# A first self-attention divided one batch late, its memory rounds on two bank pairs, and expert constants formed in the sorting gap

**Profile.** How to read it: one execution, slowest core, us unless ns; L and a number is a source line. 1 busy time by engine, 2 the same in 40 slices (tenths; PEclk the granted TensorE clock), 3 DMA queues, 4 the chain that set the end, 5 groups by cost and what they waited for, 6 DMA issues and landing times.

```text
span 1211.7 us, 18802 instructions
## 1 busy us (share of the span) xinstructions
PE 1022.9 (84%) x7354; PEld 634.3 (52%) x7354; DVE 568.9 (47%) x1164; ACT 374.2 (31%) x764; POOL 184.7 (15%) x220
## 2 busy tenths in 40 slices
PE   6977769999836999997876299988868999999995
PEld 3754433333326989993435256866745344444442
DVE  2767687778250000112429867635654233333334
ACT  3443235566502333330236635323322000000000
POOL 5010000000041000005002673005000011111110
PEclk9888686789867999999686799998968899999998
DMA  8000000000353545533000020203010402222201
GB/s 313 2 1 1 1 1 1 2 1 1 115 216 117 177 168 184 174 127 113 1 1 1 12 59 2 88 2 125 2 44 19 101 1 80 80 79 83 76 1 35
DMA packets 29595, 78.97 MB, mean 65 GB/s; under 512 B 6901, under 2 KB 20221, under 8 KB 24133
## 3 DMA queue, kind: packets, MB, share of 16 engines
q1 hardware_dynamic: 27972, 73.58, 18.0%
q0 software_dynamic: 1536, 4.20, 1.1%
HBM read 67.24 MB, written 10.52 MB: 64 GB/s over the span
## 4 chain that ended last, share of the span: by engine, by line
PE 40%; DVE 7%; POOL 2%; ACT 2%; issue 1%; DVEq 0%; POOLq 0%; ACTq 0%
PE psum L1473 8%; PE psum L1477 3%; PE psum L1239 3%; PE psum L1461 2%; PE psum L1503 2%; PE psum L1507 2%; PE psum L1439 2%; PE psum L1396 1%; PE psum L1454 1%; PE psum L1498 1%; PE psum L1127 1%; PE psum L1133 1%; PE psum L1346 1%; PE psum L1523 1%; PE psum L1209 1%
## 5 line engine op out<-in xcount | busy, mean ns | idle before, releaser
L1473 PE MATMUL psum<-arena 128*128 128x512 f32 (+1 forms) x192 | 93.6, 625 | 0.5 <-DVE arena L2442 0.5
L2029 DVE TENSOR_REDUCE arena<-psum 128x2 f32<-128x512 f32 x128 | 82.7, 688 | 22.7 <-PE psum L919 20.3
L1054 PE MATMUL psum<-arena 128*128 128x128 f32 x736 | 89.3, 281 | 2.7 <-DMA arena<-in_w 2.3
L1904 ACT ACTIVATE arena<-psum 128x512 f32<-128x512 f32 (+1 forms) x32 | 19.0, 593 | 227.3 <-PE psum L1477 227.3
L1054 PEld LDWEIGHTS psum<-arena 128*128 128x128 f32 x736 | 86.2, 196 | 5.0 <-DMA arena<-in_w 4.0
L1724 ACT ACTIVATE arena<-psum,arena 128x128 f32<-128x128 f32 x184 | 52.3, 368 | 110.2 <-PE psum L1054 110.2
L2165 DVE COPY arena<-psum 128x256 f32<-128x256 f32 x23 | 9.7, 425 | 160.0 <-PE psum L1042 160.0
L1066 PE MATMUL psum<-arena 128*128 x368 | 83.1, 380 | 0.0
L729 POOL TENSOR_TENSOR arena<-arena 128x512 f32<-128x512 f32 (+1 forms) x32 | 40.4, 1264 | 256.3 <-ACT arena L1904 256.3
L1700 ACT ACTIVATE arena<-psum 128x1024 f32<-128x1024 f32 x64 | 65.4, 1024 | 40.5 <-PE psum L941 37.7
L1066 PEld LDWEIGHTS psum<-arena 128*128 128x128 f32 x368 | 68.4, 191 | 8.2
(11 more groups left out here) (341 smaller groups left out, 1918.5 us busy)
## 6 DMA issues: line engine op xcount, KB each, us to landing
arena<-in_w SPq DMA_DIRECT2D x31, 1024.0 KB, 5.1
arena<-in_experts SPq DMA_DIRECT2D x8, 1248.0 KB, 5.9
arena<-mixed SPq DMA_DIRECT2D x16, 256.0 KB
arena<-mixed SPq DMA_DIRECT2D x8, 512.0 KB
sorted<-arena SPq DMA_DIRECT2D x1, 2944.0 KB, 17.9
arena<-sorted SPq DMA_DIRECT2D x23, 128.0 KB, 5.0
returned<-arena SPq DMA_DIRECT2D x23, 128.0 KB, 1.7
arena<-in_ctx SPq DMA_DIRECT2D x2, 1024.0 KB, 6.8
```

The lines of the kernel that those rows point to most:

```text
L1054: last = pe.matmul(bank(n)[:, i * P:(i + 1) * P], w1_tile[:, r % 2, k, features], xst[:, r % 2, k, :], start=(k == 0), stop=(k == KC - 1))
L1473: pe.matmul(out, e[w][:, k, :], xe6[:, half, k, :], start=(k == 0), stop=False)
L2029: ax_max.by(dve.tensor_reduce(nmx[:, b % 2, :, h], bank(u % 2).rearrange("p (t s) -> p t s", t=2), AX.X, ALU.max, negate=True))
```

**Starting point.**

| what | value |
|---|---|
| time, median of 3 runs | 1224.31 us (1207.39 to 1693.59) |
| profiled execution, its own time | 1213.48 us |
| its span in the profile | 1211.7 us |
| mean granted TensorE clock | 0.879 |
| busy: PE, DVE, ACT, POOL | 1022.9, 568.9, 374.2, 184.7 us |
| first half of x turned from | 5.87 us |
| second half of x turned from (PE idle 5.24 us before it, for that DMA) | 13.46 us |
| loop over batches, from the first turn_scores0 to the first turned tile of the next stage's input | 74.69 to 147.29 us |
| 72 to 142 us: busy PE, DVE, ACT; granted clock | 53.68, 48.61, 24.57 us; 0.82 |
| 344 to 373 us: busy PE, DVE, POOL; granted clock | 2.25, 9.18, 17.05 us; 0.50 |
| 547 to 586 us: busy PE, DVE, POOL; granted clock | 29.81, 16.22, 15.87 us; 0.84 |

**Reference program.**

```python
def _L0_attn_ref(x, Wq, Wk, Wv, memory, memory_norm, memory_weight):
    ...                                            # N_QUERY 4, N_HEAD 8, D_HEAD 8
    scores = jnp.einsum('bsqhd,bthd->bqhst', qh, kh) * scale
    probs = jax.nn.softmax(scores, axis=-1)
    a_dot = jnp.einsum('bqhst,bthd->bsqhd', probs, vh)
    sigma_q = jax.nn.elu(q.reshape(b, s, N_QUERY, D_KV))
    a_mem = sigma_q @ memory / (sigma_q @ memory_norm)
    w = jax.nn.sigmoid(memory_weight)
    out = a_dot * (1.0 - w) + a_mem * w
...
def _L0_ffn_ref(x, rw1, rw2, w1, b1, w2, b2):
    ...                                            # 8 experts, TOP_K = 2
    for e in range(E):
        Ye = _gelu(x @ w1[e] + b1[e]) @ w2[e] + b2[e]
        Ce = _gelu(b1[e]) @ w2[e] + b2[e]          # the expert's constant
        for k in range(TOP_K):
            mask = idx[..., k] == e
            active = jnp.any(mask).astype(x.dtype)
            term = jnp.where(mask[..., None], Ye, Ce)
            out = out + active * wgt[..., k:k + 1] * term
...
x = _layernorm(x + _L0_attn_ref(x, ...), axis=-1)
x = _layernorm(x + _L0_xattn_ref(x, ctx_2048, ...), axis=-1)
x = _layernorm(x + _L0_ffn_ref(x, ...), axis=-1)
```

**Patch.** In the first attention, the second half of x is fetched ahead of the cross-attention's weights, context and constants. The projection of values moves into units 6 and 7, elu into unit 7. The bias of the cross-attention's values is no longer added to them: its product with wo is added to bo once (output_bias_x, bo_x), and ScalarE copies the values out in eight instructions. The scores of batch 0 come ahead of the memory rounds, which alternate between banks 2, 3 and banks 6, 7, and whose division VectorE now does (memory_out0). finish0 for a pair comes one softmax later. In the feed-forward part the constants of experts 5 to 0 are formed as their weights arrive, ahead of the row tiles, the eight products with wct go with the row turns 1 to 8, VectorE adds them there, and the statistics of the layer norm follow each group of gathered rows.

```diff
@@ -530,12 +532,12 @@
             halves = a["x"].rearrange("(n j p) d -> n p j d", p=P, n=2)
             sp.dma_start(x[:, 0:NT // 2, :], halves[0]).then_inc(loaded["x"].sem, 16)
             sp.dma_start(w_a0, a["w_attn0"]).then_inc(loaded["w_attn0"].sem, 16)
+            sp.dma_start(x[:, NT // 2:NT, :], halves[1]).then_inc(loaded["x_late"].sem, 16)
             late = columns(PACKS["consts"][:[n for n, _, _ in PACKS["consts"]].index("selmax")])
             sp.dma_start(w_x0, a["w_xattn0"]).then_inc(loaded["w_xattn0"].sem, 16)
             sp.dma_start(ctok, a["ctx"].rearrange("(j p) d -> p j d", p=P)).then_inc(loaded["ctx"].sem, 16)
             sp.dma_start(con[:, P:late], a["consts"][:, P:late]).then_inc(loaded["consts"].sem, 16)
-            sp.dma_start(x[:, NT // 2:NT, :], halves[1]).then_inc(loaded["x_late"].sem, 16)
-            sp.dma_start(con[:, late:], a["consts"][:, late:]).then_inc(loaded["consts"].sem, 16)
+            sp.dma_start(con[:, late:], a["consts"][:, late:]).then_inc(loaded["consts_late"].sem, 16)
...
@@ -764,17 +766,17 @@
                                      start=(k == 0), stop=(k == KC - 1))
                 q_ps.by(last)
 
-            def project_v0():
-                pe.wait_ge(q_sb.sem, 6)
-                for b in range(B):
+            def project_v0(i):
+                if i == 0:
+                    pe.wait_ge(q_sb.sem, 6)
+                for b in range(8 * i, 8 * i + 8):
                     for r in range(2):
                         for k in range(KC):
-                            last = pe.matmul(bank(2 + b // 8)[64 * r:64 * r + 64, (b % 8) * 32:(b % 8 + 1) * 32],
+                            last = pe.matmul(bank(2 + i)[64 * r:64 * r + 64, (b % 8) * 32:(b % 8 + 1) * 32],
                                              xt[:, k, b * S:(b + 1) * S],
                                              a0["wv"][:, k, :].rearrange("p (q r c) -> p q r c", r=2, c=DH0)[:, :, r, :],
                                              start=(k == 0), stop=(k == KC - 1))
-                    if b % 8 == 7:
-                        v_ps.by(last)
+                v_ps.by(last)
 
             def project(u):
...
@@ -808,17 +810,19 @@
                                          start=True, stop=True)
                     rep_ps.by(last)
 
+            def output_bias_x():
+                pe.wait_ge(pj_sb.sem, NT)
+                for h in range(2):
+                    last = pe.matmul(bank(0)[S * h:S * h + S, 0:1], x0["wo"][0:S, :], x0["bv"][0:S, :], start=True, stop=True)
+                vx_ps.by(last)
+
             def values_in_x(j):
-                if j == 0:
-                    pe.wait_ge(st_ready.sem, 2 * NT)
                 for p in range(2):
-                    if j >= 2:
-                        pe.wait_ge(vx_sb.sem, 2 * (j - 2) + p + 1)
                     for sc in range(2):
-                        last = pe.matmul(bank(4 + 2 * (j % 2) + p)[:, sc * S:(sc + 1) * S],
-                                         ctok[64 * p:64 * p + 64, j, sc * P:(sc + 1) * P],
+                        at = j % 4 * P + sc * S
+                        last = pe.matmul(bank(4 + 2 * (j // 4) + p)[:, at:at + S], ctok[64 * p:64 * p + 64, j, sc * P:(sc + 1) * P],
                                          x0["wv"][64 * p:64 * p + 64, :], start=True, stop=True)
-                    vx_ps.by(last)
+                vx_ps.by(last)
 
             def scores0(b):
...
@@ -841,7 +845,7 @@
                     for e in range(2):
                         rows = slice(64 * e, 64 * e + 64)
                         at = (j % 2) * 130 + pair * 65
-                        last = pe.matmul(bank(4 + 2 * (j // 2 % 2) + e)[:, at:at + 65], sig0[rows, pair, j * P:(j + 1) * P],
+                        last = pe.matmul(bank(2 + 4 * (j // 2 % 2) + e)[:, at:at + 65], sig0[rows, pair, j * P:(j + 1) * P],
                                          a0["mem"][rows, :], start=True, stop=True, tile_position=(64 * e, 0),
                                          skip_group_check=True)
                 mem_ps.by(last)
@@ -860,6 +864,8 @@
 
             def values0(b):
                 pe.wait_ge(pt0_ready.sem, b + 1)
+                if b == 0:
+                    pe.wait_ge(mem_read.sem, NT)
                 if b >= 1:
                     pe.wait_ge(ov0_sb.sem, b)
                 for q in range(4):
@@ -885,18 +891,30 @@
                     rotate(u - 1)
                 if u >= 2:
                     replicate(u - 2)
-            project_v0()
-            for j in range(NT):
+                if 6 <= u < NT:
+                    project_v0(u - 6)
+                if u == NT:
+                    output_bias_x()
+            pe.wait_ge(qr_ready.sem, NT)
+            for j in range(NT // 2, NT):
                 values_in_x(j)
-            pe.wait_ge(pj_sb.sem, NT)
+            pe.wait_ge(vx_sb.sem, 1)
             scores0(0)
             pe.wait_ge(v_sb.sem, 4)
+            pe.wait_ge(elu_ready.sem, 1)
+            memory0(0)
+            memory0(1)
+            pe.wait_ge(vx_sb.sem, 1 + NT // 2)
+            memory0(2)
...
+            memory0(3)
+            pe.wait_ge(st_ready.sem, 2 * NT)
+            for j in range(NT // 2):
+                values_in_x(j)
+            for j in range(4, NT):
+                memory0(j)
+            pe.wait_ge(mem_read.sem, 6)
             scores0(1)
-            pe.wait_ge(vx_sb.sem, 2 * NT)
-            pe.wait_ge(elu_ready.sem, 1)
-            for j in range(NT):
-                memory0(j)
-            pe.wait_ge(mem_read.sem, NT)
+            pe.wait_ge(vx_sb.sem, NT + 1)
             for b in range(B + 2):
                 if b < B:
                     turn_scores0(b)
...
@@ -1026,20 +1044,26 @@
                     if p == 3 and b >= 1:
                         out_x(b - 1)
 
-            def unseen(experts, out):
-
-                for e in experts:
-                    for ic in range(IC0):
-                        last = pe.matmul(out[0:E0, 0:D], b1_cols[:, e, ic, :], w2v[:, e, ic, :],
-                                         start=(e == experts[0] and ic == 0), stop=(e == experts[-1] and ic == IC0 - 1))
-                ce_ps.by(last)
+            def unseen(e):
+                for ic in range(IC0):
+                    last = pe.matmul(bank(7)[0:E0, 0:D], b1_cols[:, e, ic, :], w2v[:, e, ic, :],
+                                     start=(e == EARLY[0] and ic == 0), stop=(e == 0 and ic == IC0 - 1))
+                if e == 0:
+                    ce_ps.by(last)
 
             def turn_rows(r):
                 pe.wait_ge(xs_in[r % 2].sem, xs_in[r % 2].base + 16 * (r // 2 + 1))
                 if r >= 2:
                     pe.wait_ge(xst_sb.sem, xst_sb.base + r - 1)
+                if r == 1:
+                    pe.wait_ge(ceb_sb.sem, 1)
+                if 3 <= r < NT + 3:
+                    pe.wait_ge(const_read.sem, r - 2)
                 for k in range(KC):
                     last = pe.transpose(bank(6 + r % 2)[:, k * P:(k + 1) * P], xs[:, r % 2, k * P:(k + 1) * P], ident)
+                if 1 <= r <= NT:
+                    last = pe.matmul(bank(6 + r % 2)[:, D:2 * D], wct[0:2 * E0, (r - 1) * P:r * P], ceb[0:2 * E0, :],
+                                     start=True, stop=True)
                 xst_ps.by(last)
 
...
                 last = pe.matmul(bank(5)[:, 0:2 * E0], c["ones"], marks[:, j, :], start=(j == 0),
@@ -1091,15 +1116,20 @@
             pe.matmul(bank(6)[:, 0:NT * E0], c["before"], both, start=True, stop=False)
             last = pe.matmul(bank(6)[:, 0:NT * E0], c["ones"], earlier, start=False, stop=True)
             cnt_ps.by(last)
+            for e in (5, 4):
+                pe.wait_ge(w12_in[e].sem, w12_in[e].base + 16)
+                unseen(e)
             pe.wait_ge(wc_ready.sem, 1)
             for i in range(2):
                 for t in range(4):
                     last = pe.transpose(bank(2 + i)[0:2 * E0, t * P:(t + 1) * P], weight_c[:, 4 * i + t, :], ident)
                 wct_ps.by(last)
+            for e in range(3, -1, -1):
+                pe.wait_ge(w12_in[e].sem, w12_in[e].base + 16)
+                unseen(e)
             pe.wait_ge(tiles_ready.sem, tiles_ready.base + 1)
             pe.wait_ge(wct_sb.sem, 2)
-            pe.wait_ge(cet_sb.sem, 1)
-            pe.wait_ge(w12_in.sem, 16 * (E0 - len(EARLY)))
+            pe.wait_ge(b2_in.sem, 16)
             turn_rows(0)
             for r in range(ROW_TILES + 1):
                 if r + 1 < ROW_TILES:
@@ -1108,15 +1138,6 @@
                     up(r)
                 if r >= 1:
                     down(r - 1)
-            unseen(range(min(EARLY)), bank(6))
-            pe.wait_ge(b2_in.sem, 16)
-            pe.wait_ge(ceb_sb.sem, 1)
-            for j in range(NT):
-                if j >= 2:
-                    pe.wait_ge(const_read.sem, j - 1)
-                const_ps.by(pe.matmul(bank(j % 2)[:, 0:D], wct[0:2 * E0, j * P:(j + 1) * P], ceb[0:2 * E0, :],
```

(149 more changed lines are left out.)

4 lines of the change are left out of this document (2 added, 2 removed).

**Estimate beforehand.** The whole time was taken as a chain of stages, with TensorE not full in the three changed stretches. Terms -3.5 - 9 - 12 - 10 - 2 + 3.5 = -33 us, from 1213.48 to about 1180; predicted 1181 us, range 1163 to 1201.

**Effect.** Faster: a run takes 3.2% less time than it did.

The changed kernel took 1179.89 us in the median (1167.24 to 1189.69), the kernel before 1219.51 us (1207.39 to 1693.59) in the same comparison; the ratio is 0.9678 with a 95% interval of 0.9617 to 0.974. The profiled execution took 1176.63 us, its span is 1174.8 us, its mean granted clock 0.893 (before 0.879). Ratios compare fast runs alone, which leaves out the 1693.59 us, while the profile of the kernel with the division put back on time is that of a slow run, 1204.81 us.

The account below looks back on a forecast made before the run.

Parts of the forecast that it names:

- the wait in the batch loop: Batch loop: VectorE idles 2.5 us per pair because finish0 precedes the next softmax; up to 15 us, counted as 12.
- the work behind the gather: Feed-forward part: 11.4 us of additions and statistics behind the last gathered rows; about 1.3 us stay, so 10 go.
- the clock was taken as given: Batch loop: TensorE's chain at a low clock would keep some of up to 15 us, so 12 were counted.
- fetching the second half of x earlier: Ahead of the batch loop: takes most of a 5.24 us wait, about 3.5 us.
- a guess of 9: Ahead of the loop: bias adds off VectorE, hidden value projection and elu, overlapped memory rounds; 9 us by estimate.
- the constants would keep TensorE warm: Feed-forward part: 20.89 us of constants move into a 22.18 us TensorE gap and keep it warm for first tiles; -2.
- products in the tile loop: Feed-forward part: eight products in the tile loop, which TensorE bounds, add 3.5 us.
- the late constants hid behind the gather already: Feed-forward part: late constants already hidden by the gather; the path there is 11.4 us of additions and statistics.
- The way to a slower time: Gap constants at 0.50 clock take 42 us, delay first tile 15; products, unit loop grow; about 1228 us; over 2% slower 0.03.

**Why the prediction was right.**

The time was 1179.89 us against a forecast of 1181 us, and the two largest terms, the wait in the batch loop and the work behind the gather, came out in the main by the mechanisms that were named. That the times lie 1 us apart is luck. The forecast took 33 us off the 1213.48 us of the profiled execution; the two profiled executions differ by 36.9 us and the medians by 39.6. Terms that were too small and one that was too large cancelled in part.

The main cause is the later division of the batch loop, with 16.0 of the 36.9 us. VectorE runs its list in order; in the kernel before, the division for a pair of batches stood ahead of the next softmax and waited 2.2 to 2.5 us for the turned output of TensorE in four of the five pairs in the middle of the loop, which took 9.23 to 9.48 us; in the fifth it waited 0.92 us, and the pair took 7.92. With the division one softmax later, alone in the kernel before, the pair took 7.02 us, VectorE did not idle, and the stretch from the first turned scores to the layer norm fell from 71.4 to 55.7 us; the whole change gave 55.4. With the division put back on time in the changed kernel, that stretch was 66.1 us. Rows of the kernel before show that the softmax was ready while the division waited:

```profile
102.26 1.97 PE L831 MATMUL psum<-arena 32*64 32x256 f32 x16
...
105.17 0.91 PE L876 MATMUL psum<-arena 128*128 128x128 f32 x4
...
108.19 1.23 DVE L1948 TENSOR_REDUCE arena<-psum 128x16 f32<-128x1024 f32 x1
```

The scores of the next softmax (L831) were complete at 104.23 us. VectorE stood idle until the division could start on the turned output (L876) at 106.19 us, and the softmax (L1948) began at 108.19 us. The Trainium skill says in "PSUM — Partial Sum Buffer", section "Engine vs sequencer instructions", that the queues of ScalarE, VectorE and GpSimdE are strictly first in, first out. The trace agrees: the softmax was ready for 1.96 us of the wait of 2.49 us and did not pass the division.

The loop's term was too small: 12 us were forecast, 2.5 us in each of six pairs less something that TensorE at a low clock was expected to keep; it was 16.0. The sum over the pairs was not how it came about: the five pairs gave 10.4 us (45.55 to 35.12), and 5.6 us came from the two ends of the loop, where VectorE's last two waits for the turned output fell from 4.87 to 0.58 us. The failed step is that the clock was taken as given. It followed the idle time: 0.86 in the middle of the loop with the wait, 1.00 without it. With products that nobody reads put into TensorE's wait, and VectorE's order as before, the clock rose to 1.00 and the pair fell from 9.48 to 8.02 us. So in a long pair 1.46 us of the 2.46 came by way of the clock, and 1.0 us by the order alone.

The stretch ahead of the loop was forecast at -12.5 us (3.5 for fetching the second half of x earlier, and a guess of 9 for work taken off VectorE, hidden or overlapped) and gave -10.6. The earlier fetch started the first projection 4.9 us earlier (3.5 forecast). The rest gave 5.7, so the guess of 9 was too large: TensorE worked from 47 to 64 us without a pause at a granted clock of 0.50. In one profile with a wait of 1.41 us just ahead of it filled with other products, the clock stayed at 1.00 in these rounds and the loop began 6.05 us earlier; the time of that kernel was no lower (ratio 0.9716, 0.9643 to 0.9788). With the fetch of x late again, the stretch from the first projection to the loop took 47.3 us instead of 53.4, at a clock of 1.00, so without the slow rounds the guess would have been too small. That kernel's loop began 1.2 us earlier than the changed kernel's, and its ratio was 0.9686 against 0.9678, so no gain of the early fetch at the loop is shown, though it was forecast at 3.5. Why the clock stayed low in the changed kernel is open, and how the gain divides among the parts of the guess was not tested. The Trainium skill, in "TensorE: Matmul & The Clock Gate", section "Part 1: The HAM clock gate", says that the number of slow products of one kernel differs from run to run with the phase of the clock gate. That kernels with the same wait differ, 0.50 in three profiles and 1.00 in one that came 5.5 us later, fits with it and does not prove it.

The feed-forward part was forecast at -8.5 us (-10 behind the gather, -2 since the constants would keep TensorE warm, +3.5 for products in the tile loop) and gave -9.5. Behind the last gathered rows 1.46 us are left of 11.40, as forecast. But a second step failed, that the late constants hid behind the gather already and that the 11.40 us were additions and statistics alone: VectorE lost 2.3 us there, from 573.81 to 576.11 us, 1.88 of them idle, to the sum of the constants and the first product with it. With the constants formed in the gap and all else put back behind the gather, 9.20 us were left.

The constants fitted the gap, ending 6.8 us ahead of the first sorted rows. That they would keep TensorE warm for the first tiles was wrong: after 6.84 us of idle, the first products with the weights took 5.93 us, before 6.12. The first row turn came 2.0 us sooner after the layer norm, which matches the number of that term by luck; its cause was not traced. The eight products were sized at 3.5 us in all, 0.44 each; a tile with one took 8.07 us, one without 7.25, so one costs 0.82. Without the products the tile loop was 5.2 us shorter. The kernel before had waits of 2.7 us for weights in the tile loop that are missing in the changed one, and so the loop grew by only 2.4 us. With products, additions and statistics put back behind the gather, and the constants still formed in the gap, the feed-forward part took 258.3 us: most of the gain (265.9 to 258.3) is there without moving the additions. Their move took 7.7 us off the end and put 5.2 into the loop; the 1.9 us that it gave in all is less than the 2.4 us by which this part differs between profiles of the same code (256.4 to 258.8), so it is not shown.

The way to a slower time, by moved constants that run at the low clock of the gap and hold back the first tile, did not happen: they ran at a granted clock of 1.00, 13.98 us for the last 64 instructions.

**What to carry to other kernels.**

In an in-order engine, look for the instruction that waits for another engine while ready work stands behind it; moving it one iteration later took out the wait here without a new buffer, and the engine's own busy time then gave the new period (7.02 us for a pair). Count the partner engine's clock with it: where TensorE idled in each round, its products were slower, and filling its idle time gave back 1.46 us of the 2.46 that a round had lost, although the order stayed. Before moving work out of a tail into a loop, ask which engine bounds the loop and measure the period with and without it (0.82 us for one product here, against the 0.44 that had been forecast).

**What the runs showed of the hardware that was not expected.**

TensorE stayed at a granted clock of 0.50 from 47 to 64 us while its rows show it busy without a pause, with products of 64 rows by 64 or 65 columns and 32 by 256. In one profile each, the same products in the same order ran at 1.00 when the wait of 1.41 us ahead of them was filled, and also when the wait came 5.5 us later and was left in place. Work whose results nobody reads, 1.99 us of it in a wait of 2.2 us, raised the granted clock from 0.86 to 1.00 and shortened a round from 9.48 to 8.02 us; the ratio to the kernel before was 0.9879 (0.983 to 0.9928).
